# Two units of 32 samples first and a full unit last, in a kernel for a recurrent feature-interaction tower

## The edit

The unit sizes become 32, 32 and seven times 64. Unit 1 is transposed directly after layer 0 of unit 0, and copied there by ScalarE, and no longer inside layer 1 of unit 0. Eight gathers of unit 2 are issued at once after those of units 0 and 1, and the rest are spread over units 0 and 1. Unit 2 is transposed in layer 2 of unit 0 and unit 3 in layer 2 of unit 1, ahead of its last group. GpSimd takes part in layer 2 of unit 0 with two chunks. The fifth GpSimd chunk of layer 2 is taken in the last two units and no longer in the last three. Own chunks are loaded ahead of the far ones. The blocks of the dense layers follow the samples in order, so that the first block is units 0 to 2.

```diff
@@ -15,7 +15,8 @@
 K = 64
 TILE = 512
 PAIR = 2 * TILE
-UNITS = (32, 64, 64, 64, 64, 64, 64, 64, 32)
+UNITS = (32, 32, 64, 64, 64, 64, 64, 64, 64)
+SMALL = 2
 NC = M * K // P
 GC = 2
 NG = NC // GC
@@ -55,14 +56,12 @@
 
 def mlp_block(u):
 
-    if 1 <= u < len(UNITS) - 2:
-        return (u - 1) // 2, 64 * ((u - 1) % 2)
-    return len(UNITS) // 2 - 1, {0: 0, len(UNITS) - 2: 32, len(UNITS) - 1: 96}[u]
+    return divmod(sum(UNITS[:u]), P)
 
 
 def mlp_stage(u):
 
-    return ((u - 1) // 2, (u - 1) % 2) if u else (0, 0)
+    return divmod(u - 1, 2) if u else (0, 0)
 
 
 def build(nc, fold, row_base, dense_t, ids, table, w0_fwd, w0_bwd, w1, w2, w_top1, b_top1, w_top2, b_top2, w_top3, eye, y):
...
@@ -212,17 +207,17 @@
 
         def pool_chunks(p):
 
-            if p == 0:
-                return ()
-            return (2, 3, 8, 9, 11) if p >= NU - 3 else (2, 3, 8, 9)
+            if p < SMALL:
+                return 8, 9
+            return (2, 3, 8, 9, 11) if p >= NU - 2 else (2, 3, 8, 9)
 
         def dve_chunks(p):
 
             if p == NU - 1:
                 return ((12, 1), (13, 1), (14, 2), (0, 2), (4, 2), (6, 2), (10, 1))
-            if p == 0:
-                return tuple((c, GC) for c in (14, *range(0, NC - LC, GC)))
-            return ((14, 2), (0, 2), (4, 2), (6, 2), (10, 1 if p >= NU - 3 else 2))
+            if p < SMALL:
+                return ((14, 2), (0, 2), (2, 2), (4, 2), (6, 2), (10, 2))
+            return ((14, 2), (0, 2), (4, 2), (6, 2), (10, 1 if p == NU - 2 else 2))
 
         def late_dve_chunks(p):
 
...
@@ -337,8 +332,8 @@
             load_shared(0)
             wait_stored(1)
             load_rep(1)
+            load_own(1, 0)
             load_far(1)
-            load_own(1, 0)
             for g in range(1, NL - 1):
                 load_own(1, g)
             for p in range(NU - 1):
@@ -346,8 +341,9 @@
                 if p + 2 < NU:
                     wait_stored(p + 2)
                     load_rep(p + 2)
+                    load_own(p + 2, 0)
                     load_far(p + 2)
-                    for g in range(NL - 1):
+                    for g in range(1, NL - 1):
                         load_own(p + 2, g)
 
 
...
@@ -398,32 +395,31 @@
             gather(FJS[0])
             pool.wait_ge(rows_ready, 2)
             gather(FJS[1])
+            gather(8)
             for p in range(NU):
-                step = 4 if p < 2 else 3
+                before, after = {0: ((2, 2, 2, 2), 0), 1: ((4, 4, 3, 3), 6)}.get(p, ((3, 3, 3, 3), 4))
                 pool.wait_ge(ring_ready, layer1_turn(p, 0) + 1)
                 if p == 0:
                     sum_z(0, 0)
-                gather(step)
+                gather(before[0])
                 pool.wait_ge(ring_ready, layer1_turn(p, 2) + 1)
                 if 1 <= p < NU - 1:
                     sum_z(p - 1, 2)
-                gather(step)
-                if p < 2:
+                gather(before[1])
+                if p < SMALL:
                     far_products(p + 1)
                 pool.wait_ge(ring_ready, layer1_turn(p, 4) + 1)
-                gather(step)
+                gather(before[2])
                 pool.wait_ge(ring_ready, layer1_turn(p, 6) + 1)
-                if 2 <= p < NU - 1:
+                if SMALL <= p < NU - 1:
                     far_products(p + 1)
-                gather(step)
-                if pool_chunks(p):
-                    layer2(p)
+                gather(before[3])
+                layer2(p)
                 if p == NU - 1:
                     break
                 sum_z(p, 1)
                 sum_z(p + 1, 0)
-                if p:
-                    gather(4)
+                gather(after)
 
 
         @block.scalar
...
@@ -493,6 +488,8 @@
 
             def copy_rep(p):
                 act.wait_ge(rep_in, 16 * (p + 1))
+                if p:
+                    act.wait_ge(ring_ready, layer0_turn(p - 1, G0 - 1) + 1)
                 for t in range(width(p) // TILE):
                     last = nc.scalar.activation(aux[:, TILE * t:TILE * t + TILE], x0rep[:, TILE * t:TILE * t + TILE], ACT.Copy)
                 last.then_inc(rep_copied, 1)
@@ -533,11 +530,10 @@
             copy_x0(0)
             copy_rep(0)
             layer0_done(0)
+            copy_x0(1)
             act.wait_ge(mlp_in, 8 * 16)
             for p in range(NU):
                 i, q = mlp_stage(p)
-                if p < 2:
-                    copy_x0(p + 1)
                 if q == 0 and i:
                     copy_z01(i - 1)
                     copy_z2(i - 1)
@@ -555,7 +551,7 @@
                 layer1_done(p)
                 if p + 1 < NU:
                     layer0_done(p + 1)
-                if 3 <= p + 2 < NU:
+                if p + 2 < NU:
                     copy_x0(p + 2)
                 if q == 0 and i:
                     finish_h1(i - 1)
...
@@ -705,7 +701,8 @@
                 pe.wait_ge(gathered[p % 2], gathered_until(p))
                 if p:
                     pe.wait_ge(x0_copied, p)
-                    pe.wait_ge(ring_ready, layer0_turn(p - 1, G0 - 1) + 1)
+                    if width(p - 1) > TILE:
+                        pe.wait_ge(ring_ready, layer0_turn(p - 1, G0 - 1) + 1)
                 i = mlp_stage(p)[0] - 2
                 if i >= 1:
                     pe.wait_ge(y_ready, i)
...
@@ -828,6 +825,7 @@
             keep_busy(32, acc[1])
             pe.wait_ge(w0_sym, 1)
             layer0(0)
+            transpose_x0(1)
             pe.wait_ge(w1_in, 16)
             pe.wait_ge(w2_in, 16)
             pe.wait_ge(mlp_in, 8 * 16)
@@ -839,8 +837,6 @@
                         fold_z01(i - 1)
                     if q == 0 and i and g == 4:
                         fold_z2(i - 1)
-                    if p < 2 and g == 1:
-                        transpose_x0(p + 1)
                     if p == NU - 1 and g == 2:
                         pe.wait_ge(x0_copied, NU)
                         mlp_h2(i - 1)
@@ -852,7 +848,7 @@
                         layer2_group(p - 1, n)
                 begin_unit(p, 2)
                 for n in range(DEFERRED if p == NU - 2 else NG):
-                    if 3 <= p + 2 < NU and n == (3 if p == 1 else 1):
+                    if p + 2 < NU and n == {0: 5, 1: 7}.get(p, 1):
                         transpose_x0(p + 2)
                     if n == 3 and q == 0 and i:
                         pe.wait_ge(ring_ready, layer0_turn(p + 1, G0 - 1) + 1)
```

More of the change, by code:

```diff
@@ L109, in build @@
         relu_z = [sb(f"relu_z{l}", [P, TILE]) for l in range(NZ)]
-        z = [[sb(f"z{l}_{n}", [P, P]) for n in range(3)] for l in range(NZ)]
+        z = [[sb(f"z{l}_{n}", [P, P]) for n in range(2)] for l in range(NZ)]
         mlp_in_01 = sb("mlp_in_01", [2 * K, P])
@@ L198, in z_of @@
             i, at = mlp_block(u)
-            return z[l][z_buffer(i)][:, at:at + UNITS[u]]
-        def z_buffer(i):
-            return 2 if i == NB - 1 else i % 2
+            return z[l][i % 2][:, at:at + UNITS[u]]
         def units_until(i):
-            return NU if i == NB - 1 else 2 * i + 3
+            return 2 * i + SMALL + 1
         def gathered_until(u):
@@ L301, in load_own @@
                 if p >= 2:
-                    sp.wait_ge(p2_used, NL * (p - 2) + (min(2 * g + 3, NL) if p == 2 else g + 2))
+                    sp.wait_ge(p2_used, NL * (p - 2) + (min(2 * g + 3, NL) if width(p) > width(p - 2) else g + 2))
                 if g == 0:
@@ L380, in sum_z @@
                     pool.wait_ge(z_step, steps[0])
-                if mlp_block(p) == (2, 0):
-                    pool.wait_ge(z_folded, 2)
+                i, at = mlp_block(p)
+                if i >= 2 and at == 0:
+                    pool.wait_ge(z_folded, 2 * (i - 1))
                 add(z_of(p, l), r[:, 0:s], r[:, s:2 * s], z_added[l])
@@ L391, in layer2 @@
             def layer2(p):
-                pool.wait_ge(x2_sb_ready, p)
+                pool.wait_ge(x2_sb_ready, p + 1)
                 for c in pool_chunks(p):
@@ L469, in layer1_done @@
                     act.wait_ge(p2_dve, sum(dve_steps(n) for n in range(p)))
-                if pool_chunks(p):
-                    spread(p, bank(p, 1), x2_sb, width(p) // 2, x2_sb_ready)
+                spread(p, bank(p, 1), x2_sb, width(p) // 2, x2_sb_ready)
                 if p:
@@ L637, in layer2_late @@
             def layer2_late(p):
-                dve.wait_ge(x2_sb_ready, p)
+                dve.wait_ge(x2_sb_ready, p + 1)
                 for c, n in late_dve_chunks(p):
@@ L654, in _ @@
             dve.wait_ge(base_in, 16)
-            small = FJS[0]
+            small, at = FJS[0], sum(FJS[:SMALL])
             nc.vector.tensor_tensor(rows_sb[:, 0:small], ids_sb[:, 0:small], base_sb[:, 0:small],
                                     ALU.add).then_inc(rows_ready, 1)
[L658 to L661, removed]
+            nc.vector.tensor_tensor(rows_sb[:, small:at], ids_sb[:, small:at], base_sb[:, 0:small], ALU.add)
```

(11 more changed lines are left out.)

## The program it belongs to

```
e = stack([tbl_f[ids[:, f]] for f in 0..31], axis=1)      # 512 x 32 x 16, float32
x0 = xk = e
for W in (W0, W1, W2):                                    # 32 x (32 or 64) x 64
    xk = relu(einsum('bmd,bhd,mhk->bkd', x0, xk, W))
    outs.append(sum(xk, axis=2))                          # 512 x 64 each
h = concatenate([*outs, dense_ctx], axis=1)               # 512 x 208
h = maximum(h @ W_top1 + b_top1, 0)                       # 512 x 512
h = maximum(h @ W_top2 + b_top2, 0)                       # 512 x 256
y = h @ W_top3                                            # 512 x 1
```

## Baseline

| what | value |
|---|---|
| median of 3 runs | 352.31 us (351.36 to 353.06) |
| profiled execution, its own time | 351.17 us |
| span of the profiled execution | 349.3 us |
| TensorE matmuls busy | 304.4 us, 87% |
| VectorE busy | 289.3 us, 83% |
| GpSimd busy | 236.2 us, 68% |
| ScalarE busy | 90.8 us, 26% |
| HBM read | 76.40 MB |

### Its profile

The page is one execution under the profiler, slowest core; times in us unless marked ns, Lnnn a source line. Parts: engine busy times, 40 slices in busy tenths (PEclk is TensorE's granted clock), DMA queues, the critical chain, the costliest instruction groups (busy, mean ns, idle before and its releaser), DMA issues.

```text
span 349.3 us, 4483 instructions
## 1 busy us (share of the span) xinstructions
PE 304.4 (87%) x1766; PEld 140.5 (40%) x1766; DVE 289.3 (83%) x169; ACT 90.8 (26%) x179; POOL 236.2 (68%) x247
## 2 busy tenths in 40 slices
PE   0195809988999899899999999989998999699997
PEld 0192505522333243334433343644333435446466
DVE  2018529999999999999999999999999998694850
ACT  1001032114501350136012711190109101710412
POOL 4777773487988788779878897769723940194240
PEclk9998788999999999999999999999999999989999
DMA  6578399679879929952995199609980790030000
GB/s 214 139 214 330 86 363 377 253 207 413 306 248 365 364 60 413 413 195 54 404 412 207 34 372 409 261 5 323 420 327 1 274 339 38 2 120 0 2 0 2
DMA packets 23791, 78.27 MB, mean 224 GB/s; under 512 B 11509, under 2 KB 16121, under 8 KB 18522
## 3 DMA queue, kind: packets, MB, share of 16 engines
q1 hardware_dynamic: 12466, 75.35, 56.4%
q10 hardware_dynamic: 7208, 1.58, 2.3%
q0 software_dynamic: 4096, 1.06, 2.1%
HBM read 76.40 MB, written 1.57 MB: 223 GB/s over the span
## 4 chain that ended last, share of the span: by engine, by line
PE 55%; DVE 18%; DMA 9%; POOL 6%; issue 6%; ACT 4%; SPq 1%; ACTq 0%; DVEq 0%
PE acc L694 46%; POOL gath L363 6%; DVE ring L619 6%; DMA x0sh_own<-x_scratch 6%; DVE x0sh_own L635 5%; DVE ring L606 4%; PE aux L815 2%; PE x_ps L694 2%; ACT x_sb L435 2%; DVE x0sh_shared L635 2%; DMA x_scratch<-x_t 1%; DVE x0sh_shared L630 1%; PE aux L714 1%; DMA gath<-table,rows_sb 1%; PE aux L796 1%
## 5 line engine op out<-in xcount | busy, mean ns | idle before, releaser
L694 PE MATMUL acc<-ring,w_sb 128*64 128x512 f32 (+1 forms) x720 | 148.5, 558 | 15.6 <-DVE ring L606 10.1
L363 POOL DMA_INDIRECT gath<-table,rows_sb x128 | 121.8, 952 | 41.6 <-issue 32.8
L619 DVE TENSOR_TENSOR ring<-x0sh_own,x_ps 128x2048 f32<-128x2048 f32 (+1 forms) x54 | 106.7, 2040 | 3.2 <-PE acc L694 3.2
L395 POOL TENSOR_TENSOR x0sh_own<-x0sh_own,x_sb 128x1024 f32<-128x1024 f32 (+1 forms) x35 | 76.7, 2229 | 39.5 <-ACT x_sb L435 39.5
L694 PEld LDWEIGHTS acc<-ring,w_sb 128*64 128x64 f32 x720 | 58.0, 140 | 98.0 <-issue 67.0
L694 PE MATMUL acc<-x0sh_own,w_sb 128*64 128x512 f32 (+1 forms) x384 | 80.6, 568 | 0.3 <-DVE x0sh_own L635 0.3
L635 DVE TENSOR_TENSOR x0sh_own<-x0sh_own,x_ps 128x2048 f32<-128x2048 f32 (+2 forms) x36 | 67.6, 1937 | 0.0
L435 ACT ACTIVATE x_ps<-acc 64x512 f32<-64x512 f32 (+1 forms) x70 | 36.9, 527 | 82.9 <-PE acc L694 77.1
L606 DVE TENSOR_TENSOR ring<-x0sh_own,aux 128x2048 f32<-128x2048 f32 (+1 forms) x18 | 36.3, 2043 | 26.7 <-DMA x0sh_own<-x_scratch 26.6
L694 PEld LDWEIGHTS acc<-x0sh_own,w_sb 128*64 128x64 f32 x384 | 27.1, 137 | 46.0 <-issue 40.4
L619 DVE TENSOR_TENSOR ring<-x0sh_shared,x_ps 128x2048 f32<-128x2048 f32 (+1 forms) x18 | 36.1, 2041 | 3.4 <-PE acc L694 3.4
(11 more groups left out here) (53 smaller groups left out, 117.5 us busy)
## 6 DMA issues: line engine op xcount, KB each, us to landing
x0sh_own<-x_scratch SPq DMA_DIRECT2D x14, 2048.0 KB, 14.8
x0sh_own<-x_scratch SPq DMA_DIRECT2D x18, 1024.0 KB, 8.1
x0sh_shared<-x_scratch SPq DMA_DIRECT2D x7, 2048.0 KB, 7.7
x0rep<-x_scratch SPq DMA_DIRECT2D x7, 512.0 KB, 7.6
gath<-table,rows_sb POOLq DMA_INDIRECT x128
x0sh_own<-x_scratch SPq DMA_DIRECT2D x4, 512.0 KB, 5.9
x0sh_shared<-x_scratch SPq DMA_DIRECT2D x2, 1024.0 KB, 8.3
w_sb<-w SPq DMA_DIRECT2D x2, 512.0 KB, 7.1
```

Of the source, the lines that this page charges most:

```text
L363: pool.indirect_dma_start(out=gath[p % 2][:, D * jj:D * jj + D], out_offset=None, in_=table, in_offset=bass.IndirectOffsetOnAxis(ap=rows_s ...
L395: nc.gpsimd.tensor_tensor(chunk, chunk, x2_sb[:, 0:width(p)], ALU.mult).then_inc(p2_pool, 1)
L619: nc.vector.tensor_tensor(by_tile(ring_slot(p, turn), p), by_tile(x0_chunks(p, GC * g, GC), p), over_tiles(x1_ps, p, GC), ALU.mult).then_i ...
L694: last = nc.tensor.matmul(to[64 * t:64 * t + 64, 0:n], w, prod[:, n * t:n * t + n], start=start, stop=stop)
```

## Timing with the edit

The edit saved 1.3% of the run time.

The changed kernel takes 346.62 us (median of 4 runs, 345.42 to 347.53), against 352.04 us for the kernel before (4 runs). These two medians are 1.5% apart; the ratio on record, with its 95% interval, is 0.987 (0.983 to 0.991), so 1.3% less time, and that figure is used here. The span of the profiled execution went from 349.3 to 344.5 us.

A forecast was written before the change was run, and what follows sets the result against it. VectorE was to set the pace away from the ends, TensorE in the tail. Opening 76, late gathers 3.5, full units 176.6, chunk 1.1, tail 73.4 plus 15 gave a span of 345.6, so 348.5 us, range 343 to 353.5.

The forecast's parts named there:

- a sum of 345.6: Whole span: opening, late gathers, full units, returned chunk and grown tail together 345.6 us, against 349.3 before.
- The opening at 76 us: Start to unit 2's layer 1: eight gathers for small unit 1, so that layer begins at about 76 us, not 99.3.
- 41 forecast: Opening: unit 1's first product on VectorE estimated at 41 us, instead of 49.73.
- near 46 us: Opening: unit 2's last gathers end near 46 us.
- the 13.4 us: Unit 2's time from transpose to first product before (67.83 to 81.25), assumed again for units 2 and 3.
- The early transpose as a part of it: Opening: the transpose no longer stalls layer 1 of unit 0; no separate size given.
- 3.5 us for unit 3's two late gathers: Unit 3: two gathers behind GpSimd's sums land near 83 us, VectorE wants products at 93.7; costs about 3.5 us.
- The full units at 176.6 us: Middle: five full units at VectorE's pace, 35.3 us each, take 176.6 us.
- 1.1 for the chunk given back: Unit 6 gives a chunk back to VectorE, costing 1.1 us.
- The tail growing by 15 us: End, 73.4 us before: 32 more samples at TensorE's pace add 7 us in each of layers 1 and 2, one in layer 0.
- Its strongest case to the other side: Units 2 and 3 each late by 4 us more, longer last unit leaves TensorE waiting: 356 us; slower 0.16.

## Afterwards

### Why the prediction was right, and where it was off

The change made the kernel 1.3% faster, 346.6 us where 348.5 had been forecast, inside the range of 343 to 353.5. The span was 344.5 us against a sum of 345.6. That the sum came within 1.1 us is partly luck: its terms missed by +0.9 us (the late gathers), +1.0 (the full units) and -2.9 (the end), and the misses offset each other. The forecast also looked for the gain in the opening: at 17.6 us for 32 samples, the price of the middle, its terms give 5.7 us there and 2.6 at the end, and the end gave 5.6.

**The main cause.** Most of the net gain is made in the last two units. From the layer 1 of unit 7 to the end the changed kernel takes 85.5 us where the kernel before took 73.4: 12.0 us more, for 32 more samples that cost 17.6 us in the middle. That is 5.6 us gained, while everything ahead of it loses 0.8 at the same price. Of the 5.6 us, 3.8 can be named. In layer 2 of unit 7 TensorE must wait until ScalarE has spread the layer 1 result and freed its bank, which takes 5.4 us (2.33, 2.40 and 0.60 with the pauses between). Meanwhile TensorE has only layer 0 of the next unit. With a small unit next it is done early and stands 3.29 us; with a full one it stands 1.18: 2.1 us. Behind the longer gap the granted clock fell to half, 1.2 of 2.4 GHz (0.64 and then 0.51 in stretches of 2 us), and 16 matmul records took 5.35 us instead of 3.65: 1.7 us. The clock's part is shown by a run: the kernel before with nothing added but 13 filler matmuls in that gap, whose results nobody uses, kept the clock up, took 71.7 us from the layer 1 of unit 7 to the end instead of 73.4, and had a ratio to the unaltered kernel before of 0.996 (0.994 to 0.998). The 2.1 us are read from traces only; the kernel before agrees one unit earlier, where the next unit is full and TensorE stands 1.17 us. The other 1.8 us are for the most part the price: the end runs at TensorE's pace, where the added matmuls come to about 15.8 us by their records, and the middle at VectorE's, where 32 samples take 17.6. Priced at 15.8, the end gains 3.8 us and the rest of the kernel 1.0.

The order of the units alone does not bring the gain. With the opening of the kernel before and the units 32, six times 64, 32, 64, so that the last unit is full and a small one stands ahead of it, the kernel was 1.4% slower than before (1.011 to 1.017), with a gap of 3.28 us and half clock behind it, one unit earlier. So the gap came with the small unit and not with the last place. What made that order slower than the kernel before, which has one such gap too, was not separated. That the change helps because both small units now stand where such a gap costs little is argued from this, not tested.

The Trainium skill, in the section "What's actually happening" of its page TensorE: Matmul & The Clock Gate, says that the array's clock is passed at half rate once TensorE has been idle. The trace of the kernel before agrees: 1.00 until the gap of 3.29 us, 0.64 and 0.51 behind it, 1.00 again later, and 1.00 throughout when the gap is filled. A wait of 1.18 us left the clock at 1.00.

**Point by point.**

- *The opening at 76 us: right in number, by another path.* Unit 2's layer 1 began at 75.89 us, and at equal samples the opening gained 5.7 us. Unit 1 needs eight gathers instead of sixteen, and its first product came at 43.1 us (41 forecast). The forecast then had unit 2's last gathers end near 46 us and its first product 13.4 us after its transpose. The gathers ended at 50.0, the transpose came at 52.55 and the product at 62.86, 10.3 us later. From unit 1's first product on, VectorE waited only 0.20 and 0.56 us until 75.89, so its own work set that mark as much as the gathers did. Nor does the 13.4 us measure the loads: in the kernel before VectorE was at work on layer 1 right up to the product at 81.25 (timeline of the kernel before, VectorE):

```profile
76.86 4.47 DVE L619 TENSOR_TENSOR ring<-x0sh_shared,x_ps 128x2048 f32<-128x2048 f32 x2
```

- *The early transpose as a part of it: not borne out, and open in size.* The forecast let the transpose stop stalling unit 0's layer 1. With the transpose alone put back, unit 1's first product came at 43.27 instead of 43.11 us. The load behind unit 1's store was issued at the same time in both, 37.2 us. But two more traces with the early transpose have that product at 42.38 and 40.50 us. The whole kernel with the late transpose had a ratio of 0.991 (0.987 to 0.994), not separable from the 0.987 of the change.
- *3.5 us for unit 3's two late gathers: right in place, 4.4 measured, by another path.* The gathers landed near 83 us, as forecast. The forecast's own figures, 83 and 13.4 less 93.7, give 2.7 and not 3.5 us. It let the delay reach VectorE through the loads alone. Instead TensorE stood 5.83 us for the gathers and then ran at a granted clock of 0.50, until VectorE had to wait 2.14 us for a free slot; at the loads it waited 0.18 us.
- *The full units at 176.6 us and 1.1 for the chunk given back: nearly.* They took 1.0 us more between units 3 and 6. Unit 6, whose chunk went back to VectorE, took 1.1 us more.
- *The tail growing by 15 us: the term that was mis-sized.* It grew by 12.0. The forecast counted the added matmuls (15; 15.8 by the records, since layer 0 adds 2.1 us and not 1) and took the rest of the old tail over unchanged. It missed that the old tail held 3.8 us of gap and slow clock that go with a small unit there. Its strongest case to the other side, that a longer last unit leaves TensorE waiting between its layers, came out the other way at unit 7: the wait fell from 3.29 to 1.18 us.
- *The gains read off one by one are not additive in the opening.* With two gathers of unit 3 issued earlier the stall shrank by 4.1 us, of which 2.35 came back as waits for GpSimd's layer 2 products, and the kernel stayed at a ratio of 0.986 (0.982 to 0.990). Unit 4's gathers then held the next transpose for 1.99 us, and layer 1 of unit 4 began at 150.90 instead of 150.77 us. With four gathers put into an idle time of GpSimd's, unit 2 fell to 35.2 us, but in unit 3 TensorE waited 3.17 us for a sum queued behind gathers; from unit 1's first product to the layer 1 of unit 4 it took 108.9 us instead of 107.7, and the ratio, 0.983 (0.979 to 0.988), is not separable from that of the change. By these traces GpSimd's in-order queue, 1.25 us per gather with sums and products between, takes much of the opening's gain back; no run turned a shorter wait there into time.

What stays open is how much of the whole the opening is worth by itself: no kernel had the new opening with the old end. That the opening and the middle together bring next to nothing (-5.7 and +6.5 us) is read from marks of one trace of each kernel, not from an experiment. These marks scatter in the opening: up to unit 1's first product three traces with the same code differ by 2.6 us. The end is firmer, with 85.4 to 85.5 us from the layer 1 of unit 7 on in four traces with the new order.

### What to carry to other kernels

Compare stages at equal work done, not at equal unit numbers: here a ledger of marks put most of the net gain of a change aimed at the opening at the end. When a pipeline runs units of different size, look at which waits the shorter unit's work no longer covers, and price the gap with the slow matmuls behind it; a few filler matmuls that fit into the gap test this in one run, and ones that do not fit hide it. Where one engine issues gathers, sums and products from one in-order queue, count what is ahead of the next two or three items, since here removing one wait moved it to the next, twice. Before crediting an edit with an earlier mark, look whether the trace was already ahead where the edit first acts.

### What the runs showed of the hardware

- TensorE's granted clock fell at gaps of 3.28, 3.29 and 5.83 us, and not always only when the work began again. In the kernel before it was 1.00 during a stretch of 3.0 us with 0.01 us busy, then 0.64 and 0.51. In the gap of 5.83 us of the changed kernel it had already fallen: 0.84 on average over a stretch with nothing busy, and 0.50 behind it. With the small unit last but one it was 0.86 in the idle stretch before 267.5 us. A single wait of 1.18 us left it at 1.00. But after waits of 1.77, 0.58 and 1.73 us with 0.65 us of matmuls between them (two gathers of unit 3 issued earlier) 8 transposes took 1.12 us, as they did behind the gap of 5.83 us, and not the 0.66 us that they took at full clock. The stretches are those at the gap of 5.83 us:

```profile
79.00:83.00 4.00, 0.00 (x0) 0.84 0.44 168
83.00:85.00 2.00, 1.97 (x14) 0.50 0.10 8
85.00:87.00 2.00, 2.00 (x9) 0.50 0.57 99
```

- Two traces whose store was issued 2.4 us apart (31.18 and 33.60 us), the first while the DMA engines were full (share 1.02), issued the load behind it at the same time, 37.16 and 37.22 us. Two more traces with the early store issued it at 36.05 and 35.47, so that time scatters by 1.7 us with the code unchanged.
- Filler matmuls of 128 columns took 0.12 us a record here (26 in 3.17 us, 40 in 4.73), and 0.145 in the warm-up before the first layer (64 in 9.25).
